# Routing and layer norms in pieces, weight copies spread over two batches, a deeper weight ring and another order of the last tiles

## The diff under test

- The copy of the expert weights into the packed form, which stood on the SyncE queue ahead of step 0, is issued one expert at a time at steps 35 to 77; the load of w2 for the small product c2 goes to step 20, the two clears of the scatter target to steps 26 and 84.
- On VectorE the choice of experts (one block of a batch) becomes seven pieces in seven steps, the giving of places six, the statistics and the application of each layer norm two each. The products that wait for them lie some steps later; in the giving of places the counts are copied out of the shared PSUM bank first, which is given back then.
- The ring of expert weights holds seven tiles in place of four.
- The tiles of a set begin 9 steps later. The 23 tiles of the set of batches 5 and 6 lie three steps apart for the first 13 and one step apart for the other 10, in place of 1.5 throughout, and the last set follows at 569 in place of 555. The places of the last batch are counted behind 11 of the 23 tiles in place of 17, its rows scattered between the two groups. The gathers of batches 5 and 6 lie half a step apart, and the z of successive batches at least six steps apart, so that batch 6's comes ahead of batch 7's gathers.

```diff
-WRING = 4
+WRING = 7
-YT_TURN, PROJ, LN1_AT, POW1_AT, LN1B_AT, T1T, HROW, HT, GATE, POS = 77, 79, 80, 81, 83, 84, 86, 88, 92, 96
-SLOTS_AT, SCATTER_AT, T1B_AT = 97, 101, 116
+YT_TURN, PROJ, STATS1_AT, POW1_AT, LN1B_AT, T1T, HROW, HT, GATE = 77, 79, 81, 83, 85, 88, 90, 92, 94
+CHOOSE_AT, POS, PLACES_AT = 95, 102, 103
+SLOTS_AT, SCATTER_AT, T1B_AT = 108, 110, 116
+W2S_AT, W_ROWS_AT, W_ROWS_EVERY, CLEAR_AT = 20, 34, 6, (26, 84)
-MOE_FIRST = [136, 296, 424, 520, 555]
-MOE_EVERY = [8, 5, 4, 1.5, 1]
-SCATTER_EVERY = [4, 4, 4, 2, 0.25]
-GATHER_EVERY = [4, 4, 4, 2, 2, 1, 1, 0.5]
+MOE_FIRST = [145, 305, 433, 519, 569]
+MOE_EVERY = [8, 5, 3.7, 1.5, 1]
+SCATTER_EVERY = [4, 4, 4, 1.2, 0.25]
+GATHER_EVERY = [4, 4, 4, 2, 2, 0.5, 0.5, 0.5]
+TAIL_AMONG = 13
+for i in range(TILES[NS - 2]):
+    U[TILE0[NS - 2] + i] = 519 + 3 * i if i < TAIL_AMONG else 519 + 2 * TAIL_AMONG + i
-Z_AT = {b: GATHER[b] + int(2 * NT * GATHER_EVERY[b]) + 2 for b in range(B)}
+    Z_AT[b] = max(GATHER[b] + int(2 * NT * GATHER_EVERY[b]) + 2, Z_AT[b - 1] + 6 if b else 0)
...
 # SyncE, ahead of the loop
-            sp.dma_start(w2s[:, :, :], w2.rearrange("e (c p) d -> p (e c) d", p=P)).then_inc(s_big, 16)
-            sp.dma_start(w_dram[:, :, W_UP:W_DOWN], w1).then_inc(s_wrow, 16)
-            for e in range(E):
-                sp.dma_start(w_dram[e, :, W_DOWN:W_NB]..., w2[e]...).then_inc(s_wrow, 16)
-            for n in range(2):
-                sp.dma_start(x_dram[n]..., osb[:, 0:1, :].to_broadcast([P, MOST, C])).then_inc(s_clear, 16)
 # SyncE, in the loop
+                if s == W2S_AT:
+                    sp.dma_start(w2s[:, :, :], ...).then_inc(s_big, 16)
+                e, r = divmod(s - W_ROWS_AT, W_ROWS_EVERY)
+                if r == 1 and 0 <= e < E:
+                    sp.dma_start(w_dram[e, :, W_UP:W_DOWN], w1[e]).then_inc(s_wrow, 16)
+                    sp.dma_start(w_dram[e, :, W_DOWN:W_NB]..., w2[e]...).then_inc(s_wrow, 16)
+                if s in CLEAR_AT:
+                    sp.dma_start(x_dram[CLEAR_AT.index(s)]..., ...).then_inc(s_clear, 16)
...
 # VectorE: the same instructions, spread
-                b = batch_at(s, LN1B_AT)
-                if b is not None:
-                    layernorm_apply(t1, 0, b, s_ln1)
+                for part in range(2):
+                    b = batch_at(s, STATS1_AT + part)
+                    if b is not None:
+                        layernorm_stats(0, part)
+                    b = batch_at(s, LN1B_AT + part)
+                    if b is not None:
+                        layernorm_apply(t1, 0, b, s_ln1, part)
+                for part in range(1, 7):
+                    b = batch_at(s, CHOOSE_AT + part)
+                    if b is not None:
+                        choose_experts(b, part)
+                for part in range(1, 6):
+                    b = batch_at(s, PLACES_AT + part)
+                    if b is not None and b == SETS[SET_OF[b]][-1]:
+                        give_places(SET_OF[b], part)
...
 # giving of places, its first piece
+                    v.tensor_copy(flat(counts[:, 0:n + 1, :]), misc[:, 0:E * (n + 1)]).then_inc(misc_emptied, 1)
```

More of the change, by code:

```diff
@@ L91 @@
         free = GATHER[b] + int(2 * NT * GATHER_EVERY[b])
-Z_AT = {b: GATHER[b] + int(2 * NT * GATHER_EVERY[b]) + 2 for b in range(B)}
-ZT_LAG, OUT_LAG, LN2_LAG, POW2_LAG, LN2B_LAG = 2, 4, 5, 6, 8
+Z_AT = {}
+for b in range(B):
+    Z_AT[b] = max(GATHER[b] + int(2 * NT * GATHER_EVERY[b]) + 2, Z_AT[b - 1] + 6 if b else 0)
+ZT_LAG, OUT_LAG, STATS2_LAG, POW2_LAG, LN2B_LAG = [[wide if Z_AT[b] < B * STEPS else close for b in range(B)]
+                                                   for wide, close in ((4, 2), (6, 4), (8, 6), (10, 7), (12, 8))]
 SCATTERED_AT = [STEPS * bs[-1] + SCATTER_AT + int(2 * NT * len(bs) * SCATTER_EVERY[g]) for g, bs in enumerate(SETS)]
-END = Z_AT[B - 1] + LN2B_LAG + 2
+END = Z_AT[B - 1] + LN2B_LAG[B - 1] + 3
 def misc_table():
@@ L109, in misc_table @@
                      (at + VPROJ, 2, "v", b + 1)]
-        uses += [(Z_AT[b] + ZT_LAG, 6, "zT", b), (Z_AT[b] + OUT_LAG, 6, "out", b)]
+        uses += [(Z_AT[b] + ZT_LAG[b], 6, "zT", b), (Z_AT[b] + OUT_LAG[b], 6, "out", b)]
     for g, bs in enumerate(SETS):
@@ L264, in build @@
         picked = sb("picked", [P, 2 * NT + 1, E], BF16)
+        counts = sb("counts", [P, 2 * NT + 1, E])
         past = sb("past", [P, E, NT * 2])
@@ L430, in load_expert @@
                 if k == 0:
-                    sp.wait_ge(s_wrow, 16 * (E + 3))
+                    sp.wait_ge(s_wrow, 16 * (2 * E + 2))
                 if k >= WRING:
@@ L461, in _ @@
             load_stack(0, 1)
-            sp.dma_start(w2s[:, :, :], w2.rearrange("e (c p) d -> p (e c) d", p=P)).then_inc(s_big, 16)
-            sp.dma_start(w_dram[:, :, W_UP:W_DOWN], w1).then_inc(s_wrow, 16)
-            for e in range(E):
[L465 to L469, removed]
-            for n in range(2):
-                sp.dma_start(x_dram[n].rearrange("(n p) c -> p n c", p=P),
-                             osb[:, 0:1, :].to_broadcast([P, MOST, C])).then_inc(s_clear, 16)
             for s in range(END):
@@ L498, in _ @@
                         load_stack(b, 1)
+                if s == W2S_AT:
+                    sp.dma_start(w2s[:, :, :], w2.rearrange("e (c p) d -> p (e c) d", p=P)).then_inc(s_big, 16)
+                if s == W_ROWS_AT:
+                    sp.wait_ge(s_vc, 2)
+                    sp.dma_start(w_dram[:, :, W_NB:W_C2].rearrange("e p c -> p e c"),
+                                 nb1[:, :].rearrange("p (e c) -> p e c", c=NC)).then_inc(s_wrow, 16)
+                e, r = divmod(s - W_ROWS_AT, W_ROWS_EVERY)
+                if r == 1 and 0 <= e < E:
+                    sp.dma_start(w_dram[e, :, W_UP:W_DOWN], w1[e]).then_inc(s_wrow, 16)
+                    sp.dma_start(w_dram[e, :, W_DOWN:W_NB].rearrange("p (c d) -> p c d", d=C),
+                                 w2[e].rearrange("(c p) d -> p c d", p=P)).then_inc(s_wrow, 16)
+                if s in CLEAR_AT:
+                    sp.dma_start(x_dram[CLEAR_AT.index(s)].rearrange("(n p) c -> p n c", p=P),
+                                 osb[:, 0:1, :].to_broadcast([P, MOST, C])).then_inc(s_clear, 16)
                 if s == C2_AT + 2:
@@ L513, in _ @@
                 for b in range(B):
-                    if s == Z_AT[b] + LN2B_LAG + 1:
-                        sp.wait_ge(s_ln2, b + 1)
+                    if s == Z_AT[b] + LN2B_LAG[b] + 2:
+                        sp.wait_ge(s_ln2, NT * (b + 1))
                         sp.dma_start(out_t[b], osb[:, :, :]).then_inc(s_out, 16)
@@ L613, in _ @@
                 if b is not None:
-                    pool.wait_ge(s_ln1, b + 1)
+                    pool.wait_ge(s_ln1, NT * (b + 1))
                     if b >= TBRING:
@@ L662, in _ @@
                             .then_inc(s_z, 1)
-                    if s == Z_AT[b] + POW2_LAG:
+                    if s == Z_AT[b] + POW2_LAG[b]:
                         pool.wait_ge(s_var[1], b + 1)
@@ L755, in _ @@
                             .then_inc(misc_emptied, 1)
-                b = batch_at(s, GATE + 1)
+                b = batch_at(s, CHOOSE_AT + 1)
                 if b is not None:
@@ L849, in link @@
                 dve.wait_ge(s_chain, links[0])
[L851 to L859, removed]
@@ L861, in layernorm_apply, with chained, chain, layernorm_stats @@
-            def layernorm_apply(dst, which, b, done):
+            def chained():
+                dve.wait_ge(s_chain, links[0])
+            def chain(ins):
+                links[0] += 1
+                ins.then_inc(s_chain, 1)
+            def layernorm_stats(which, part):
+                if part == 0:
+                    v.memset(ve[which][:, :], 0.0)
+                    for n in range(NT):
+                        ins = v.bn_stats(bn[which][:, n, :], res[which][:, n, :])
+                    chain(ins)
+                if part == 1:
+                    chained()
+                    for n in range(NT):
+                        ins = v.bn_aggr(mv[which][:, n, :], bn[which][:, n, :])
+                    link(ins)
+                    v.tensor_scalar(ve[which][:, :], mv[which][:, :, 1], LN_EPS, None, ALU.add).then_inc(s_var[which], 1)
@@ L862, in layernorm_apply @@
+            def layernorm_apply(dst, which, b, done, part):
                 dve.wait_ge(s_rstd[which], b + 1)
[L863 to L866, removed]
+                for n in (2 * part, 2 * part + 1):
+                    v.scalar_tensor_tensor(dst[:, n, :], res[which][:, n, :], mv[which][:, n, 0:1],
+                                           rstd[which][:, n:n + 1].to_broadcast([P, C]), ALU.subtract, ALU.mult)\
+                        .then_inc(done, 1)
@@ L868, in flat @@
             def flat(t):
                 return t.rearrange("p n c -> p (n c)")
[L871 to L901, removed]
@@ L903, in give_places @@
-            def give_places(m):
-                n = NT * len(SETS[m])
[L906 to L918, removed]
```

(126 more changed lines are left out.)

## The computation

```python
q, k, v = split(x @ W_attn + b_attn)               # 16 heads of 8
probs = softmax(causal(q k^T / sqrt(8)))
fire  = sigmoid(softplus(steepness) * (probs - 0.1 * |threshold|))
mod   = probs * (fire + sigmoid(leak) * (1 - fire))
y     = (mod / (sum(mod) + 1e-8)) @ v
x1    = layernorm(x + y @ W_proj + b_proj)
t     = x1 @ W_in + b_in
# router: softmax over 8 experts, the best 2, their shares normed to 1
moe   = sum over the two: share * (relu(t @ W1[e] + b1[e]) @ W2[e] + b2[e])   # 512 hidden
out   = layernorm(x1 + moe @ W_out + b_out)
```

## Where the time went without the edit

| | before |
|---|---|
| median of 3 runs (lowest to highest) | 997.99 us (996.53 to 1001.51) |
| profiled execution, own time | 996.27 us |
| its span, granted TensorE clock | 994.5 us, 0.903 |
| PE busy, weight loads | 710.4 us (71%), 561.5 us |
| DVE busy | 687.2 us (69%) |
| ACT busy | 614.6 us (62%) |
| POOL busy | 600.0 us (60%) |
| moved by the DMA queues | 116.83 MB |

### Its profile

One profiled execution on the slowest core, in us unless ns is written; L12 is line 12 of the kernel. 1 busy time (PEld: TensorE's weight loads), 2 busy tenths in 40 slices (PEclk: granted clock), 3 DMA queues, 4 the chain that ended last, 5 costly groups with the idle time before them and its releaser, 6 DMA issues.

```text
span 994.5 us, 18447 instructions
## 1 busy us (share of the span) xinstructions
PE 710.4 (71%) x5689; PEld 561.5 (56%) x5753; DVE 687.2 (69%) x1936; ACT 614.6 (62%) x1584; POOL 600.0 (60%) x814
## 2 busy tenths in 40 slices
PE   3538766777788767666887788869777886866642
PEld 1325554455666646454676676747665765766542
DVE  2645888778788878675887888878788882454222
ACT  3747876987788678766887588778675671100000
POOL 4636564875566458886654488578774693462614
PEclk9979977999899989786999799899998997999895
DMA  2991201422233214211444344425443355877631
GB/s 74 232 219 48 54 27 32 140 69 76 83 96 119 74 46 128 77 50 37 131 144 121 83 146 141 129 78 179 123 141 108 107 155 152 263 239 223 194 126 35
DMA packets 86064, 116.83 MB, mean 117 GB/s; under 512 B 10403, under 2 KB 66126, under 8 KB 85966
## 3 DMA queue, kind: packets, MB, share of 16 engines
q1 hardware_dynamic: 81870, 107.26, 37.5%
q0 software_dynamic: 4096, 8.40, 2.8%
HBM read 92.99 MB, written 26.82 MB: 120 GB/s over the span
## 4 chain that ended last, share of the span: by engine, by line
PE 23%; DVE 23%; issue 17%; POOL 14%; ACT 11%; SPq 5%; DMA 5%; POOLq 0%; ACTq 0%; DVEq 0%; PEldq 0%
DVE modt L826 6%; POOL ering L571 6%; DVE nmax L999 5%; ACT ering L773 4%; PE misc L1073 4%; PE tbank L1060 4%; POOL og L647 3%; ACT tring L721 3%; PE upbank L1114 3%; PE misc L1021 3%; PE upbank L1106 3%; POOL x_scratch L631 2%; DVE mid L976 2%; PE sbank L1129 2%; DVE t L864 2%
## 5 line engine op out<-in xcount | busy, mean ns | idle before, releaser
L571 POOL TENSOR_TENSOR ering<-ering,rden 128x512 f32<-128x512 f32 (+3 forms) x512 | 356.5, 720 | 245.5 <-DVE rden L814 243.9
L773 ACT ACTIVATE ering<-sbank,nmax 128x512 f32<-128x512 f32 (+3 forms) x512 | 269.9, 531 | 97.6 <-DVE nmax L999 93.1
L721 ACT ACTIVATE tring<-tbank,hb,hs 128x512 f32<-128x512 f32 (+1 forms) x384 | 264.4, 714 | 61.1 <-PE tbank L1060 58.2
L826 DVE SCALAR_TENSOR_TENSOR modt<-tring,ha,tbank 128x512 f32<-128x512 f32 (+1 forms) x384 | 249.9, 651 | 73.6 <-ACT tring L721 72.8
L999 DVE TENSOR_REDUCE nmax<-sbank 128x1 f32<-128x512 f32 (+3 forms) x512 | 236.6, 483 | 65.5 <-PE sbank L1131 64.1
L1060 PE MATMUL tbank<-ident,ering 128*128 128x128 f32 x1280 | 221.3, 294 | 59.5 <-POOL ering L571 44.2
L1060 PEld LDWEIGHTS tbank<-ident,ering 128*128 128x128 f32 x1280 | 152.1, 151 | 94.2 <-POOL ering L571 54.5
L1129 PE MATMUL sbank<-kstack,qstack 128*128 128x256 bf16 (+3 forms) x448 | 120.5, 313 | 38.5 <-DMA kstack<-k_scratch 24.5
L773 ACT ACTIVATION_READ_ACCUMULATOR ering<-sbank,nmax 128x1 f32 x512 | 106.4, 208 | 0.0
L1131 PE MATMUL sbank<-causal,identb 128*128 128x128 bf16 x512 | 103.0, 233 | 4.3 <-issue 0.9
L1106 PE MATMUL upbank<-xgT,wr 128*128 128x128 f32 x592 | 84.9, 289 | 19.2 <-DMA wr<-w_scratch 11.8
(11 more groups left out here) (158 smaller groups left out, 850.9 us busy)
## 6 DMA issues: line engine op xcount, KB each, us to landing
wr<-w_scratch SPq DMA_DIRECT2D x99, 578.0 KB, 4.0
qstack<-q_scratch SPq DMA_DIRECT2D x192, 32.0 KB
xg<-x_scratch SPq DMA_DIRECT2D x21, 256.0 KB, 3.2
o_scratch<-osl SPq DMA_DIRECT2D x21, 256.0 KB, 4.7
q_scratch<-qpart SPq DMA_DIRECT2D x24, 128.0 KB, 3.0
k_scratch<-kpart SPq DMA_DIRECT2D x24, 128.0 KB, 2.6
kstack<-k_scratch SPq DMA_DIRECT2D x32, 96.0 KB
x_scratch<-osb SPq DMA_DIRECT2D x2, 1472.0 KB, 11.7
```

The source lines that it names most:

```text
L571: g.tensor_tensor(e, e, rden[:, h % ERING, i:i + 1].to_broadcast([P, w]), ALU.mult).then_inc(s_prob, 1)
L721: a.activation(tring[:, n % TRING, 0:w], tbank[:, c, 0:w], ACT.Tanh, bias=hb[:, h % H:h % H + 1], scale=hs[:, h % H:h % H + 1]).then_inc(s ...
L773: a.activation(ering[:, h % ERING, P_OFF[q]:P_OFF[q] + w], sbank[:, Q_BANK[i], Q_COL[i]:Q_COL[i] + w], ACT.Exp, bias=nmax[:, h % ERING, i: ...
L826: v.scalar_tensor_tensor(modt[:, mod_place(h), CHUNK_OFF[c]:CHUNK_OFF[c] + w], tring[:, n % TRING, 0:w], ha[:, h % H:h % H + 1], tbank[:, ...
```

## A guess before measuring

Limits were taken by stage: SyncE's queue at the start, coupled engines with VectorE's order in the middle, transfers nearly as much as PE behind the attention. 13 + 12 + 8 + 3 = 36 us; 998 - 36 = 962 us, between 942 and 980.

## Timing with the edit

Run time went up by 0.81%.

The changed kernel takes 1006.25 us (median of 9 runs, 1004.62 to 1007.83) against 997.99 us: a ratio of 1.0081, 95% interval 1.0058 to 1.0105. It is slower; 962 us, between 942 and 980, had been forecast. The profiled executions show where.

What follows compares the result with a forecast made beforehand.

Steps and rivals of the forecast that it cites:

- The start, 13 us: Start, SyncE queue: copies moved into the loop end PE's 13.3 us wait for the third head group's keys; 13 us gained.
- The middle, 12 us gained: Middle: wider lags and early counts copy take most of PE's 13.7 and 10.2 us waits, smaller pieces a little; 12 us.
- VectorE's own work stays: Middle of the launch: VectorE's own work was taken to stay as it was; no size of its own.
- The end, 11 us: Behind the attention: 8 of 24.8 us of expert-weight waits, and 3 us for batch 6's z no longer between the last gathers.
- The rival named beforehand for a slower kernel: Weight copies still delay stack loads and q/k stores; PE waits some 30 us behind attention: 1000 us. No chance of its own.
- the chance of 0.03: Whole kernel: the chance given to its being slower by over 0.5%, beside 0.93 for faster and 0.04 for within 0.5%.

## Review

### Why the prediction was wrong

The forecast was 36 us less, 962 us; the kernel came out 8 us slower, at 1006.25. The changes outside the middle of the launch were put at 24 us and gained 18 to 19 when run without the rest (978.9 us against 997.0). What was done between heads 20 and 127, the routing and norms in pieces with wider lags and the tiles of the first three sets on later steps, was put at a gain of 12 us; it lost 27 us, the difference between the kernel without it and with it (978.9 to 1006.25), and in the trace the stretch grew from 671.7 to 704.8 us. That is the main cause. How the 27 us come about is known only in part.

- **The start, 13 us: right.** The weight copies no longer stand ahead of the third group's keys; at head 8 the changed kernel is 12.9 us ahead.
- **The middle, 12 us gained: the step that failed, in sign.** It had been argued from single waits that the change takes away: 13.7 us of PE for the first layer norm, 10.2 us for a bank held by the giving of places. Both went, to 3.4 us and to none. But in a stage where all engines wait on each other a removed wait is no saved time. Others took its place: GpSimd's for rden, the reciprocals that VectorE makes for each head, grew from 209.3 to 241.6 us, VectorE's for a tile's first product from 10.1 to 26.5, PE's for x rows from 12.8 to 19.8.
- **"VectorE's own work stays": wrong, by the busy time.** It rose from 687.2 to 705.4 us. Small instructions of 0.2 us with two inputs in SBUF that meet an elementwise instruction of GpSimd mostly last until that one ends, up to 0.8 to 1.3 us in the choice of experts. With each block put together again at the new steps the busy time was still 700.5 us, so about 5 us came with the cutting and 13 were there without it, at steps where a block begins while GpSimd has work in hand; at the old step the block of batch 2 began as GpSimd ran out of work. One small instruction with two inputs a head, 128 in all, added to the kernel before, made it slower by 2.7%; 128 reduces of one input in the same places by 0.3%. Their difference, 25.9 us for 44.2 us of VectorE time (20.6 us by the two profiled executions), prices the change's extra VectorE time at an estimated 8 to 10 us. The Trainium skill, "SBUF — State Buffer", section "Who interferes with whom", says that a VectorE instruction with two SBUF inputs contends with a GpSimd instruction that reads SBUF, by its second input; the 83 held ones of the 128 agree.
- **The later steps of the tiles were not priced at all.** The forecast had no term for them. With the tiles put one step back, 8 later than before in place of 9 and the third set 4 apart in place of 3.7, and everything else of the change kept, the kernel took 991.1 us: 15 of the 27 us (17 of 26 by the ratios to the kernel before). Why is open. It is not only that the tiles stand on other steps of a head: half of the gain came between heads 76 and 104, where the tiles are 5 steps apart and use all four steps alike in both kernels. The move of the tiles to the later steps alone, on a kernel with the old middle, cost 13 to 15 us too, but nothing up to head 104, and then in two lumps where PE waits for z. So equal sizes are not proof of one mechanism, and the shift by one step and the spacing of 3.7 were not run apart.
- **The pieces as such are not the culprit.** With each block put together again at the new steps the kernel took 1032.9 us, 27 us more: VectorE idles 33 us longer in the middle. The wider lags and new steps that came with the pieces, the tiles' among them, cost more than the pieces win: with everything in the middle on its old steps and in whole blocks it took 978.9 us. Pieces at the old steps were not run, and why whole blocks are so much worse at the new steps is open.
- **Left over:** with the tiles a step back 10 to 12 us stay, an estimated 6 to 7 of them held VectorE time; the rest wasn't separated. Loading the x rows ahead of the q and k stores, a suspect by its 17.6 us of PE waits, gave 1.7 us, within the scatter.
- **The end, 11 us: 8.2 by the trace.** The waits for expert weights went from 24.8 us to none, where 8 us of gain had been taken for them; the last tile's output came only 5.3 us sooner behind head 127 (145.5 to 140.2 us), since PE then waited for z (18.0 to 25.0 us), for mid, a tile's hidden values, and 11.3 us for which the profile names nobody. The last stretch, output to end, went from 34.2 to 31.3 us: 2.9 us, where 3 had been said for the z moved ahead of the last gathers. With the middle left as it was, the end gained only 5.9 us (179.8 to 173.9).

The rival named beforehand for a slower kernel, late stack loads and 30 us of PE waits behind the attention, did not occur: both stages got faster. The kernel was slower for a reason that was not on the list, and the chance of 0.03 for it was far too small for a change that moves many of the steps of a coupled stage.

### What to carry to other kernels

In a pipeline where several engines are each 70 to 80% busy and bound to each other, price a reordering by a run, and run it apart from the changes whose gain a trace shows outright: here 18 us of gain were lost under 27 us from the reordering. Before cutting or moving a VectorE block, look at what GpSimd does beside it at the new steps: small instructions with two SBUF inputs should be few, merged, or placed where GpSimd is idle. When work interleaved with a periodic loop is shifted, time the shift by itself: here one step, with a spacing of 4 in place of 3.7 in one of the sets, was worth 15 us.

### What the hardware showed that was not expected

- A VectorE tensor_tensor of 128x32 f32 that takes 0.18 us alone had a median of 0.53 us and a longest of 2.49 us beside GpSimd, and the profile counts the held time as VectorE's busy time. A tensor_reduce of one input took 0.17 to 0.19 us in all 128 cases.
- It is not only two inputs: picked<-rank, a tensor_scalar from f32 to bf16 with one, took 0.80 us as its median in the changed kernel and 0.18 at its shortest; seven of its eight ended 0.04 us behind the end of a GpSimd instruction. In the kernel before all eight took 0.18.
- PE's mean granted clock between heads 20 and 127 was 0.92 in the kernel with its middle left as before, 0.90 in the changed one and 0.89 in the one with whole blocks at the new steps, each a mean of stretches granted at half and at full clock (1.2 and 2.4 GHz). PE's busy time there was 518, 529 and 534 us and its idle time 156, 175 and 199 us: more idle time went along with a lower clock and longer products.
